# Wide attention: GpSimd normalises the last four heads of a step in two operations, and the transposes wait for each part by itself

### What does this kernel compute?

```python
def _L1_xattn_ref(q, k, v, w_q, w_k, w_v, w_o):
    H, D_K, D_V = 16, 64, 64
    qh = (q @ w_q.T).reshape(b, n, H, D_K).transpose(0, 2, 1, 3)
    kh = (k @ w_k.T).reshape(b, n, H, D_K).transpose(0, 2, 1, 3)
    vh = (v @ w_v.T).reshape(b, n, H, D_V).transpose(0, 2, 1, 3)
    scores = jnp.einsum('bhid,bhjd->bhij', qh, kh) / math.sqrt(D_K)
    scores = jnp.where(causal[None, None], scores, -jnp.inf)
    attn = jax.nn.softmax(scores, axis=-1)
    out = jnp.einsum('bhij,bhjd->bhid', attn, vh)
    return out.transpose(0, 2, 1, 3).reshape(b, n, H * D_V) @ w_o.T
```

### What does the change do?

GpSimd does three operations in a step rather than two: heads 0 to 3 in one, heads 4 and 5 in a second, heads 6 and 7 in a third. TensorE waits first for the exponentials of the step, and then ahead of the first transpose of each of the three parts for that part. VectorE's wait for the buffer of the reciprocals counts three in a step.

```diff
@@ gpsimd
-                for h in range(2):
+                for h, c, width in ((0, 0, CH), (1, 0, CH // 2), (1, CH // 2, CH // 2)):
                     pool.wait_ge(s["inv_done"], 2 * n + h + 1)
-                    p4 = probs[:, n % 2, h, :].rearrange("p (c k) -> p c k", k=S)
-                    nc.gpsimd.tensor_tensor(p4, p4, inverse[:, n % 2, CH * h:CH * h + CH].unsqueeze(2).to_broadcast([P, CH, S]),
-                                            ALU.mult).then_inc(s["prob_done"], 1)
+                    some = probs[:, n % 2, h, c * S:(c + width) * S].rearrange("p (c k) -> p c k", k=S)
+                    inv = inverse[:, n % 2, CH * h + c:CH * h + c + width].unsqueeze(2).to_broadcast([P, width, S])
+                    nc.gpsimd.tensor_tensor(some, some, inv, ALU.mult).then_inc(s["prob_done"], 1)
@@ turn(n), tensor
-                pe.wait_ge(s["prob_done"], 2 * n + 2)
+                pe.wait_ge(s["exp_done"], 2 * n + 2)
                 for h in range(2):
                     for c in range(CH):
+                        if h == 1 and c in (0, CH // 2):
+                            pe.wait_ge(s["prob_done"], 3 * n + (2 if c == 0 else 3))
+                        elif h == 0 and c == 0:
+                            pe.wait_ge(s["prob_done"], 3 * n + 1)
@@ invert(n, h), vector
-                wait(dve, s["prob_done"], 2 * (n - 2) + h + 1)
+                wait(dve, s["prob_done"], 3 * (n - 2) + (1 if h == 0 else 3))
```

### What does the profiler show before the change?

How to read it: one execution, slowest core, us unless ns; L and a number is a source line. 1 busy time by engine, 2 the same in 40 slices (tenths; PEclk the granted TensorE clock), 3 DMA queues, 4 the chain that set the end, 5 groups by cost and what they waited for, 6 DMA issues and landing times. The chain is left out here.

```text
span 1829.5 us, 46859 instructions
## 1 busy us (share of the span) xinstructions
PE 1712.9 (94%) x17896; PEld 1094.6 (60%) x17896; DVE 1096.6 (60%) x2372; ACT 872.4 (48%) x2183; POOL 640.2 (35%) x1075
## 2 busy tenths in 40 slices
PE   4999989899999999878978999979999989999898
PEld 2555554577777777656665444446777765555454
DVE  5677767566666666553176777762222336777676
ACT  3555526456555555535344444434433336454354
POOL 4466508233232322302011455500000004666673
PEclk9999989999999999999998999979999999999999
DMA  5000041000000000010000000000000010000000
GB/s 115 2 3 3 2 118 35 9 7 8 5 8 7 5 8 4 2 47 23 23 28 24 3 3 3 3 1 0 1 0 0 0 35 13 2 3 2 2 24 23
DMA packets 47823, 27.66 MB, mean 15 GB/s; under 512 B 11024, under 2 KB 44560, under 8 KB 47632
## 3 DMA queue, kind: packets, MB, share of 16 engines
q1 hardware_dynamic: 42896, 24.64, 4.9%
q10 hardware_dynamic: 4736, 0.35, 0.2%
HBM read 22.88 MB, written 2.10 MB: 14 GB/s over the span
## 5 line engine op out<-in xcount | busy, mean ns | idle before, releaser
L837 DVE TENSOR_REDUCE neg_max<-scores 128x8 f32<-128x1024 f32 x192 | 235.0, 1224 | 131.9 <-PE scores L579 45.9
L1911 POOL TENSOR_TENSOR probs<-probs,inverse 128x512 f32<-128x512 f32 x128 | 133.3, 1041 | 322.8 <-DVE inverse L2115 322.8
L547 PE MATMUL scores<-k_diag,q_all 32*128 32x512 f32 x768 | 217.0, 642 | 6.5 <-ACT k_all L706 4.4
L561 PE MATMUL turned<-q_diag,k_all 32*128 32x512 f32 x768 | 216.4, 637 | 0.5 <-ACT probs L748 0.5
L748 ACT ACTIVATE probs<-turned 128x1024 bf16<-128x1024 f32 (+1 forms) x128 | 131.2, 1025 | 172.5 <-PE turned L593 172.5
L432 POOL TENSOR_TENSOR k_diag<-k_all,hmask 128x512 f32<-128x512 f32 x96 | 100.0, 1043 | 323.2 <-ACT k_all L706 293.9
L2049 ACT ACTIVATE probs<-scores,neg_max 128x128 f32<-128x128 f32 x512 | 180.8, 387 | 5.3 <-DVE neg_max L2107 5.3
L1569 ACT ACTIVATE hidden_f<-hb_f,b_f 128x512 f32<-128x512 f32 x128 | 88.1, 688 | 129.7 <-PE hb_f L1515 129.5
L1524 PEld LDWEIGHTS yb_f<-w_f,hidden_f 128*128 128x128 f32 x1024 | 119.2, 192 | 14.8 <-issue 14.8
L2040 ACT ACTIVATE heads_t<-heads 128x512 f32<-128x512 f32 x64 | 38.3, 598 | 173.3 <-PE heads L1976 173.3
L1524 PE MATMUL yb_f<-w_f,hidden_f 128*128 128x128 f32 x1024 | 119.3, 275 | 0.0
(11 more groups left out here) (326 smaller groups left out, 3744.2 us busy)
## 6 DMA issues: line engine op xcount, KB each, us to landing
ctx_t<-in_ctx_t_dram SPq DMA_DIRECT2D x24, 256.0 KB, 3.3
w_f<-in_L_ffn_W_dram SPq DMA_DIRECT2D x16, 256.0 KB, 3.2
x_state<-in_x_dram SPq DMA_DIRECT2D x4, 512.0 KB, 8.0
ctx_t<-in_ctx_t_dram SPq DMA_DIRECT2D x16, 128.0 KB, 2.1
out_dram<-x_state SPq DMA_DIRECT2D x7, 256.0 KB, 2.3
w_f<-in_L_ffn_We_dram SPq DMA_DIRECT2D x1, 1024.0 KB, 6.4
taps_f<-in_L_ffn_conv_w_dram SPq DMA_DIRECT2D x1, 768.0 KB, 6.3
y_weights_or_value_parts<-_ffn_expert_weights_dram SPq DMA_DIRECT2D x1, 512.0 KB, 4.4
```

The source lines that it names most:

```text
L547: last = nc.tensor.matmul(scores[pair][:, (g % 2) * 512:(g % 2 + 1) * 512], cols(q_all, b, S)[quad_rows(g), :], k_diag[quad_rows(g), b % 2 ...
L561: nc.tensor.matmul(turned[:, (g % 2) * 512:(g % 2 + 1) * 512], cols(k_all, b, S)[quad_rows(g), :], q_diag[quad_rows(g), b % 2, :, :].rearr ...
L837: v.tensor_reduce(neg_max[:, b % 2, 8 * pair:8 * pair + 8], scores[pair][:, :].rearrange("p (h k) -> p h k", k=S), axis=X_AXIS, op=ALU.max ...
L1911: nc.gpsimd.tensor_tensor(p4, p4, inverse[:, n % 2, CH * h:CH * h + CH].unsqueeze(2).to_broadcast([P, CH, S]), ALU.mult).then_inc(s["prob_ ...
```

### How fast was the old version?

| | |
|---|---|
| median of 3 runs | 1828.62 us (1827.49 to 1828.67) |
| profiled execution, its own time | 1831.42 us |
| its span in the profile | 1829.5 us |
| PE busy in the span | 1712.9 us (94%) |
| DVE, ACT, POOL busy | 1096.6, 872.4, 640.2 us |
| GpSimd's normalisation, 128x512 | 128 operations, 1041 ns each, 133.3 us |
| GpSimd's cast of 128x16 in another stage | 96 operations, 296 ns each |

### What was predicted before the run?

TensorE was taken to set the wide attention's pace (53.97 of 55 us busy). Savings of 10 to 13 us plus about 0.5, less about 4 for extra waits, were netted at 8 us: 1820.5 us, range 1813 to 1829.

### Faster or slower?

Change in run time: -0.41%.

The kernel took 1821.05 us (median of 9 runs, 1820.35 to 1825.05) against 1828.67 us before (9 runs, 1826.8 to 1831.81). The ratio is 0.9959, with a 95% interval of 0.9949 to 0.9969: 7.6 us less, by the medians.

What follows compares the result with a forecast made beforehand.

Steps and rivals of the forecast that it cites:

- its gain: Wide attention: 32 steps, one of every two, save 0.3 to 0.4 us each, 10 to 13 us in all.
- all twelve early transposes: TensorE, steps that wait: twelve transposes, 44 ns each, run from 568.67 to 569.20, ahead of the last four.
- The wait goes nearly whole: TensorE's wait for GpSimd's probabilities, 0.34 us in the step shown, would vanish almost entirely.
- The average of the waits: TensorE's 15.7 us of waits for probabilities, less the longest, leaves 12.7 us, about 0.4 us in each of 32 steps.
- The lone wait at the end: TensorE's longest wait for the probabilities, 3.0 us, standing alone, would give back about 0.5 us.
- The cost of three more waits: TensorE, each of 64 steps: three more waits at 20 ns each, half a transpose, take about 4 us.
- the strongest way to a slower kernel: Each extra TensorE wait drains the matmul pipeline 60 ns, 11.5 us; time 1832 us; slower by over 0.2% had chance 0.09.
- GpSimd's later end: GpSimd's two half-width operations end at 568.95 if time goes by width, about 569.2 if each has a fixed part.

### Why was the prediction right, and where its terms missed?

**The time.** 1820.5 us was forecast with a range of 1813 to 1829, and 1821.05 us was measured. The mechanism was right: transposes moved ahead of the last wait shorten the steps that GpSimd holds up. That the net sum came out right was luck: its gain was put too high and its cost too high as well, by about the same amount.

**The main cause.** TensorE sets the pace of the wide attention, and in two of four steps, and in the last ones, its 16 transposes came behind the end of GpSimd's normalisation. Before, the value matmuls started 0.70 us after GpSimd's end (568.95 to 569.65). With the change most transposes run while GpSimd still works, and that distance is 0.32 us; GpSimd itself ends 0.15 us later, since its two half-width operations take 1.19 us instead of 1.04. The net is 0.70 - 0.32 - 0.15 = 0.23 us for each step that GpSimd holds up: twice in four steps, where 27.72 us became 27.26. Over 58 middle steps that is 6.6 us, and with 0.3 us at the first step and 1.3 us in the last ones the stage ends 8.3 us earlier. Of the 1.3 us, four steps at 0.23 us make 0.92. The other 0.41 us come from the clock: before, TensorE had stood idle for 2.97 us and did the last 16 transposes at a granted clock of 0.50, the lower of its two levels (1.2 GHz), in 1.12 us and not 0.71; with the change it had stood idle for 1.66 us and did them at 1.00.

**It is the waits that gain, not the split.** The prediction credited all twelve early transposes to the change without asking which half of it moved them. With the waits separate and GpSimd's operations left whole, the kernel took 1819.1 us, ratio 0.9949 (0.9934 to 0.9964), no slower than with both (ratio 0.9959, 0.9949 to 0.9969); four steps took 27.22 us. Splitting moves four more transposes ahead, 0.13 us (0.45 against 0.32), and pays 0.15 us for it. With the split and one wait for everything, the kernel became 8.4 us slower (ratio 1.0046): the two steps of four that waited before grew by 0.14 and 0.15 us, and the two that had not waited were now held up as well, by 0.10 and 0.07 us.

**"The wait goes nearly whole" was wrong.** The prediction held that TensorE's wait for GpSimd would vanish almost entirely. It let the transposes of one step start at 568.67 us, at the end that the profile prints for the score matmuls ahead of them, and so had twelve of them last until GpSimd was nearly done, at about 569.2. But TensorE starts the next group 0.16 us ahead of that printed end when nothing holds it up (in the kernel before, transposes began at 562.50 where the end of the matmuls ahead was printed as 562.66). GpSimd then still has to work for 0.43 us after the first transpose starts in one step of four, and for 0.61 us in another. The weight loads of the first twelve transposes are through after 0.38 us, and the last four wait: 16 transposes take 0.16 and 0.34 us more than at their own pace. The 0.16 us between a printed end and the next start agree with the Trainium skill, "Perfetto Trace Analysis", section "Tensor Engine Instruction (MATMUL, LD_WEIGHTS)", where the end of a matmul is said to be estimated, from the instruction's size and a delay of SBUF, and not observed.

**The average of the waits misled on the size.** The prediction set one wait of 3.0 us apart and spread the other 12.7 us of idle time evenly over 32 steps, 0.4 us each. This mixed two kinds. The middle steps show only 0.17 and 0.35 us of idle time in turn; the first step (1.05 us) and the last four (1.45, 1.54, 1.54 and 2.97 us) make 8.55 us of the 15.7 in all. In the middle the true cost is larger than the idle time shown: 0.96 us in four steps against 0.52 us shown, as the kernel shows in which GpSimd normalised one head of the second half (26.76 us for four steps, 1812.6 us in all, ratio 0.9919). In the last steps it is the reverse: 1.54 us of waiting are shown, and the change shortened the distance between steps only from 6.57 to 6.34 us, the same 0.23 us, because there the exponentials and GpSimd set the pace themselves: with one head in the second half GpSimd's operation was 0.64 us shorter (0.40 us for 1.04), and these steps shrank by about as much, from 6.57 to 5.91 us. That kernel gained 14.8 us in all. The change got about half of it, not the 10 to 13 us that were forecast for 32 waits. The lone wait at the end was put at about 0.5 us and gave 0.64, the 0.23 us of any held step and the 0.41 us of the clock.

**The cost of three more waits was not there.** The prediction took off 4 us for three more waits in each step, at 20 ns each, and named 60 ns each as the strongest way to a slower kernel. With three more waits that were already met in every step, and nothing else changed, the kernel took 1827.4 us against 1826.8, ratio 1.000 (0.999 to 1.0011), and 16 transposes still took 0.66 us. The forecast gain of 32 waits and the lone one, 10 to 13 us and 0.5, was too high by about as much as this term took away: the stage ended 8.3 us earlier with no cost to take off.

**GpSimd's later end.** The prediction let two half-width operations end about 0.25 us later than the whole one, if each has a fixed part. They do end later, by 0.15 us.

### What carries over to other kernels?

When a consumer waits once for several producers, let it wait for each just ahead of its use; on TensorE 192 more waits that were already met cost at most 2 us here, and nothing that could be told from noise. Split the producer's last operation only if the work that it moves ahead is longer than the time that the second operation adds: here 0.13 us against 0.15 us. What such a change is worth is read as the distance from the producer's end to the first work behind the consumer, in the steps where the producer comes last, and not from the sum of idle times.

### What did the runs show of the hardware?

- GpSimd's normalisation, an f32 multiplication whose second operand is repeated along the columns, took 399 ns for 128x128 (with one head in the second half), 614 ns for 128x256 (with the change) and 1041 ns for 128x512. The steps are 215 ns for 128 columns and 427 ns for 256, or 1.67 ns a column, and what remains without columns is about 186 ns, of which some 40 ns were hidden between two operations in a row (1.19 us for the pair). The Trainium skill, "GPSIMD Engine Reference", section "2.1 Instruction dispatch", names a software dispatch in every instruction as a cost; the fixed part here agrees with there being one, and the trace does not divide it.
- PE's busy time hid waits within a group: 54.60 of 55 us busy after the change, with 0.16 and 0.34 us of waiting in two of four steps. A transpose's printed duration was 0.22 us (median of 1024), while 16 took 0.66 us together, so their records overlap and a short wait between two of them leaves little or no idle time. The weight loads of the same transposes showed one of them (0.27 us idle ahead of the last four at 565.41), and the distance between steps showed both. By the Trainium skill, "Perfetto Trace Analysis", section "Identifying the Most-Contended Engine", matmul busy time is not a good measure of how close a kernel is to the roofline, because pipelined instructions look smaller in the trace. These rows agree that it misleads, but here it hid waiting and so looked larger.
- TensorE's granted clock was 0.50 for the last 16 transposes of the stage before the change, behind 2.97 us of idle time, and they took 1.12 us; behind 1.54 us of idle time 16 transposes took 0.71 us at 1.00.
